# Loading half of the projections' rows one stage earlier, into tiles kept for the second attention

**Profiler page.** The page is one execution under the profiler, slowest core; times in us unless marked ns, Lnnn a source line. Parts: engine busy times, 40 slices in busy tenths (PEclk is TensorE's granted clock), DMA queues, the critical chain, the costliest instruction groups (busy, mean ns, idle before and its releaser), DMA issues. The chain is left out here.

```text
span 3345.8 us, 57650 instructions
## 1 busy us (share of the span) xinstructions
PE 2955.3 (88%) x15511; PEld 2356.0 (70%) x15542; DVE 2409.5 (72%) x4802; ACT 2095.2 (63%) x4247; POOL 1359.2 (41%) x1667
## 2 busy tenths in 40 slices
PE   6848998588899969959999899999999999799677
PEld 4636666476788848748787778888888888687444
DVE  6759999665676657766676279999999999524387
ACT  3448888331566636546666488888888888322254
POOL 4400000513000047236676267777777777331131
PEclk9979999799899989979999999999999999899899
DMA  5776563413887759765656632222233222476200
GB/s 186 242 161 156 143 155 99 125 45 133 268 267 261 230 161 295 192 168 150 184 159 187 216 99 80 82 92 94 93 93 94 84 81 65 161 241 205 73 22 29
DMA packets 403247, 490.88 MB, mean 147 GB/s; under 512 B 36388, under 2 KB 251828, under 8 KB 403092
## 3 DMA queue, kind: packets, MB, share of 16 engines
q1 hardware_dynamic: 391140, 440.31, 44.3%
q0 software_dynamic: 11952, 48.78, 4.1%
HBM read 312.69 MB, written 176.31 MB: 146 GB/s over the span
## 5 line engine op out<-in xcount | busy, mean ns | idle before, releaser
L2808 POOL TENSOR_SCALAR h_probs<-h_exp,h_rowsum_inv 128x512 f32<-128x512 f32 x512 | 357.5, 698 | 273.9 <-PE h_pT L2656 256.4
L2736 DVE TENSOR_REDUCE h_neg_max<-h_scores 128x1 f32<-128x512 f32 x512 | 349.7, 683 | 141.6 <-PE h_scores L2648 141.2
L2698 ACT ACTIVATE h_exp<-h_scores,h_neg_max 128x512 f32<-128x512 f32 x512 | 356.2, 696 | 108.5 <-DVE h_neg_max L2736 100.6
L2749 DVE TENSOR_TENSOR h_probsT_lo<-h_pT,h_probsT_hi 128x512 fp32r<-128x512 f32 x512 | 348.8, 681 | 0.0
L2795 POOL TENSOR_TENSOR n_lo<-n_raw,n_hi 128x512 fp32r<-128x512 f32 x248 | 320.4, 1292 | 0.0
L2656 PE MATMUL h_pT<-ident,h_probs 128*128 128x128 f32 x2048 | 306.2, 272 | 0.9 <-POOL h_probs L2808 0.8
L2656 PEld LDWEIGHTS h_pT<-ident,h_probs 128*128 128x128 f32 x2048 | 252.9, 139 | 70.0 <-POOL h_probs L2808 2.4
L2707 ACT CAST h_probsT_hi<-h_pT 128x512 fp32r<-128x512 f32 x512 | 301.2, 588 | 0.9 <-PE h_pT L2656 0.9
L2402 PE MATMUL g_pQ<-g_w_hi,g_x 128*128 (+1 forms) x640 | 268.2, 419 | 29.1 <-DMA g_x<-xq 19.8
L2402 PE MATMUL g_pQ<-g_w_lo,g_x 128*128 (+1 forms) x640 | 255.1, 399 | 0.0
L2669 PE MATMUL h_pO<-h_probsT_hi,n_hi 128*128 128x512 f32 x512 | 244.3, 477 | 0.0
(11 more groups left out here) (419 smaller groups left out, 8430.2 us busy)
## 6 DMA issues: line engine op xcount, KB each, us to landing
e_w_raw<-in_w SPq DMA_DIRECT2D x24, 1792.0 KB
lnT<-g_out SPq DMA_DIRECT2D x160, 256.0 KB, 2.3
n_raw<-lnT SPq DMA_DIRECT2D x64, 512.0 KB, 5.3
e_w_raw<-in_w SPq DMA_DIRECT2D x24, 896.0 KB
b_q_stack<-qk SPq DMA_DIRECT2D x64, 256.0 KB
b_k_stack<-qk SPq DMA_DIRECT2D x64, 256.0 KB
xq<-f_out SPq DMA_DIRECT2D x16, 1024.0 KB, 6.8
g_x<-xq SPq DMA_DIRECT2D x64, 256.0 KB, 3.3
```

Source lines behind the costliest of these rows:

```text
L2698: nc.scalar.activation(Pr[:, r % 4], pS[r % 2][:], ACT.Exp, bias=nmax[:, r % 4:r % 4 + 1], accum_out=rsum[:, r % 4:r % 4 + 1]).then_inc(ex ...
L2736: v.tensor_reduce(nmax[:, r % 4:r % 4 + 1], pS[r % 2][:], axis=AX, op=ALU.max, negate=True).then_inc(nmax_done.sem, 1)
L2749: v.tensor_tensor(PTl[:, br * HPG + h, :, bass.ts(q, P)], pT[r % 4][:], PTh[:, br * HPG + h, :, bass.ts(q, P)], ALU.subtract).then_inc(lo_ ...
L2808: nc.gpsimd.tensor_scalar(Pn[:, r % 4], Pr[:, r % 4], rinv[:, r % 4:r % 4 + 1], 1.0, ALU.mult, ALU.mult).then_inc(norm_done.sem, 1)
```

**Timings so far.**

| what | number |
|---|---|
| median of three runs | 3331.55 us |
| profiled execution, its own time | 3347.56 us |
| its span | 3345.8 us |
| granted TensorE clock, mean | 0.956 |
| TensorE busy | 2955.3 us (88%) |
| one chunk on VectorE, its last four instructions and the clamp | 0.69 + 0.69 + 0.69 + 1.23 + 2.29 = 5.6 us |
| last chunk of the combining stage done | 1455.56 us |
| low parts of the first weight group complete | 1467.70 us |

**Computes.**

```python
x = x + jnp.tanh(g_ffn[0]) * _L0_ffn_ref(_layernorm(x, axis=-1), ...)
...
ln_out = _ln(hidden_states, ln_w, ln_b)
q = _fp8_linear_pertensor(ln_out, wq, wq_scale, q_in_scale).reshape(b, s, g, hpg, d)
q = _ln(q, qln_w, qln_b)
k = _fp8_linear_pertensor(ln_out, wk, wk_scale, k_in_scale).reshape(b, s, g, d)
k = _ln(k, kln_w, kln_b)
v = _fp8_linear_pertensor(ln_out, wv, wv_scale, v_in_scale).reshape(b, s, g, d)
core = _gqa(q, k, v).reshape(b, s, nh * d)
qx = _fp8_linear_pertensor(ln_out, wqx, wqx_scale, qx_in_scale).reshape(b, s, g, hpg, d)
...
xout = _gqa(qx, kx, vx).reshape(b, s, nh * d)
```

**Change tried.** Eight of the sixteen row tiles of the first kind are loaded during the combining stage, four each at the end of its steps 10 and 14, into a tile that becomes the high parts of the attention's second operand set. The projections load only the other eight, and issue the second group's weights after the first four of these. The list of chunks takes them a step sooner, with one in the last step. To make room, the normalised rows are kept in a ring of 12 tiles instead of 16, the fp8 magic numbers lie in the tile of the centred weights, and some tiles are declared in another order.

```diff
-    CHUNKS_AT = (0, 0, 0, 1, 0, 1, 1, 1, 1, 2, 1, 2, 1, 2, 1, 2)
+    CHUNKS_AT = (0, 0, 0, 1, 1, 1, 1, 1, 1, 1, 2, 1, 2, 1, 2, 1)
+    LOADS_AT = (10, 14)
+    XN_RING = 12
...
-        XN = m.sb("xnorm", [P, NT, D])
+        XN = m.sb("xnorm", [P, XN_RING, D])
...
-        Mg = m.sb("magic", [P, NV, S], BF16)
+        Mg = W2[:].rearrange("p a c -> p (a c)").bitcast(BF16).rearrange("p (v c) -> p v c", v=NV)
...
                 for c in chunks_at(r - 2):
                     store_xq(c)
+                if r in LOADS_AT:
+                    for n in range(S // P):
+                        load_x(sp, t, carry, carry.hi[1][:, LOADS_AT.index(r) * (S // P) + n], 0,
+                               LOADS_AT.index(r) * (S // P) + n)
...
             def norm(n):
                 act.wait_ge(rs_done, n // 2 + 1)
+                if n >= XN_RING:
+                    act.wait_ge(xt_done, ((n - XN_RING) // (S // P) + 1) * KT)
...
-        Xs = m.sb("x", [P, KT, T], F32R)
+        Xs = m.sb("x", [P, NT - SLOTS, D], F32R)
+        x_tile = [carry.hi[1][:, r] for r in range(SLOTS)] + [Xs[:, r - SLOTS] for r in range(SLOTS, NT)]
...
-            for r in range(NT):
-                for h in range(2):
-                    sp.wait_ge(carry.xq_stored[h], 16 * 2 * (r // 4 + 1))
-                x_load(0, r)
-            w_load(1)
+            for r in range(SLOTS, NT):
+                load_x(sp, t, carry, x_tile[r], 0, r)
+                if r == SLOTS + S // P - 1:
+                    w_load(1)
...
+        self.hi_second = m.sb("hi_second", [P, SLOTS, S], F32R)
+        self.x_in = [m.sem(f"x_in{j}") for j in range(NT)]
+        self.hi = [None, self.hi_second]
...
-        self.hi = m.sb("hi", [P, 2, SLOTS, S], F32R)
+        self.hi[0] = m.sb("hi_first", [P, SLOTS, S], F32R)
...
+def load_x(sp, t, carry, dst, kind, r):
+
+
+    if kind == 0:
+        for h in range(2):
+            sp.wait_ge(carry.xq_stored[h], 16 * 2 * (r // (S // P) + 1))
+    sp.dma_start(dst.rearrange("p (k c) -> p k c", k=KT).bitcast(F32),
+                 t["xq"][kind].rearrange("(k p) t -> p k t", p=P)[:, :, bass.ts(r, P)]).then_inc(carry.x_in[r], 16)
```

More of the change, by code:

```diff
@@ L1812, in combine_norm @@
         Wr = carry.w_raw
+        Out = m.sb("out", [P, 2, NV, S])
+        Ko = m.sb("kx_out", [P, 2, HC, P])
+        Vo = m.sb("vx_out", [P, 2, CG])
+        X = m.sb("x1", [P, 4, D])
+        X2 = m.sb("x2", [P, 4, D])
+        Wh = m.sb("w_hi", [P, 4, KT, CG], F32R)
         W2 = m.sb("w_centred", [P, 2, CG])
         wsum = m.sb("w_sum", [P, 2, HC])
-        Wh = m.sb("w_hi", [P, 4, KT, CG], F32R)
         Wl = m.sb("w_lo", [P, 4, KT, CG], F32R)
@@ L1826, in combine_norm @@
         Nr = m.sb("normed", [P, 2, CG])
-        Ko = m.sb("kx_out", [P, 2, HC, P])
-        Vo = m.sb("vx_out", [P, 2, CG])
-        XN = m.sb("xnorm", [P, NT, D])
+        XN = m.sb("xnorm", [P, XN_RING, D])
         idx = m.sb("row_of", [P, TOPK, NT], U32)
-        X = m.sb("x1", [P, 4, D])
         Yr = m.sb("routed", [P, 4, TOPK, D])
         s1 = m.sb("s1", [P, D])
-        X2 = m.sb("x2", [P, 4, D])
         st = m.sb("bnstat", [P, 6])
@@ L1846, in combine_norm @@
         Yb = m.sb("y", [P, 2, NV, S], BF16)
-        Mg = m.sb("magic", [P, NV, S], BF16)
-        Out = m.sb("out", [P, 2, NV, S])
+        Mg = W2[:].rearrange("p a c -> p (a c)").bitcast(BF16).rearrange("p (v c) -> p v c", v=NV)
         pX = [m.ps(f"pX{j}", [P, S]) for j in range(2)]
@@ L2049, in norm @@
                 act.wait_ge(rs_done, n // 2 + 1)
-                nc.scalar.activation(XN[:, n], X2[:, n % 4], ACT.Identity, bias=nbias[:, n:n + 1],
+                if n >= XN_RING:
+                    act.wait_ge(xt_done, ((n - XN_RING) // (S // P) + 1) * KT)
+                nc.scalar.activation(XN[:, n % XN_RING], X2[:, n % 4], ACT.Identity, bias=nbias[:, n:n + 1],
                                      scale=srow[:, n:n + 1]).then_inc(xn_done, 1)
@@ L2139, in to_fp8 @@
             def to_fp8(c):
-                y, magic = Yb[:, c % 2], Mg[:]
+                y, magic = Yb[:, c % 2], Mg
                 dve.wait_ge(y_done, c + 1)
+                if c == 0:
+                    dve.wait_ge(wk_lo, 2 * KT)
                 v.tensor_scalar(y, y, FP8_MAX, -FP8_MAX, ALU.min, ALU.max).then_inc(q_link, 1)
@@ L2217, in x_transpose @@
                 for q in range(S // P):
-                    last = nc.tensor.transpose(pX[c % 2][:, bass.ts(q, P)], XN[:, b * (S // P) + q, bass.ts(k, P)],
+                    last = nc.tensor.transpose(pX[c % 2][:, bass.ts(q, P)], XN[:, (b * (S // P) + q) % XN_RING, bass.ts(k, P)],
                                                g["ident"][:])
@@ L2302, in l1_projections @@
         w_link, r_link = m.sem("w_link"), m.sem("r_link")
-        x_in = [m.sem(f"x_in{j}") for j in range(NT)]
+        x_in = carry.x_in
         stored, v_stored = m.store_sems("stored"), m.store_sems("v_stored")
@@ L2327, in w_load @@
                 sp.dma_start(Wr[:], t["w_qkv"].rearrange("(k p) c -> p k c", p=P)[:, :, bass.ds(cg * CG, CG)]).then_inc(w_in, 16)
-            def x_load(kind, r):
-                sp.dma_start(Xs[:, :, bass.ts(r, P)].bitcast(F32),
-                             t["xq"][kind].rearrange("(k p) t -> p k t", p=P)[:, :, bass.ts(r, P)]).then_inc(x_in[r], 16)
-            for r in range(NT):
-                for h in range(2):
-                    sp.wait_ge(carry.xq_stored[h], 16 * 2 * (r // 4 + 1))
-                x_load(0, r)
-            w_load(1)
+            for r in range(SLOTS, NT):
+                load_x(sp, t, carry, x_tile[r], 0, r)
+                if r == SLOTS + S // P - 1:
+                    w_load(1)
             for h in range(2):
@@ L2347, in loads @@
                     sp.wait_ge(mm.sem, mm.done(i * NT + r))
-                    x_load(seg + 1, r)
+                    load_x(sp, t, carry, x_tile[r], seg + 1, r)
             def store(seg, i, r):
@@ L2397, in products @@
                     lo = Wl[:, bass.ds(i % 2, 1), k].rearrange("p a c -> p (a c)")
-                    tok = bass.ts(r, P)
-                    pairs = [(Xs[:, k, tok], hi), (Xs[:, k, tok], lo)]
+                    x = x_tile[r][:, bass.ts(k, P)]
+                    pairs = [(x, hi), (x, lo)]
                     for j, (lhsT, rhs) in enumerate(pairs):
@@ L2463, in next_hi @@
                     act.wait_ge(carry.raw_in[0], LOADS * 16)
-                    nc.scalar.copy(carry.hi[:, 0, slot], carry.raw[:, 0, slot]).then_inc(carry.op_hi.sem, 1)
+                    nc.scalar.copy(carry.hi[0][:, slot], carry.raw[:, 0, slot]).then_inc(carry.op_hi.sem, 1)
             scale(0, 0)
@@ L2544, in next_lo @@
                     pool.wait_ge(carry.op_hi.sem, carry.op_hi.part(0, k))
-                    nc.gpsimd.tensor_tensor(carry.lo[:, 0, slot], carry.raw[:, 0, slot], carry.hi[:, 0, slot],
+                    nc.gpsimd.tensor_tensor(carry.lo[:, 0, slot], carry.raw[:, 0, slot], carry.hi[0][:, slot],
                                             ALU.subtract).then_inc(carry.op_lo.sem, 1)
@@ L2645, in scores @@
                 lhs, rhs, tok = Q_ + br * HPG + h, K_ + br, bass.ts(q, P)
-                nc.tensor.matmul(pS[r % 2][:], Hi[:, gb, lhs, tok], Hi[:, gb, rhs], start=True, stop=False)
-                nc.tensor.matmul(pS[r % 2][:], Hi[:, gb, lhs, tok], Lo[:, gb, rhs], start=False, stop=False)
-                nc.tensor.matmul(pS[r % 2][:], Lo[:, gb, lhs, tok], Hi[:, gb, rhs], start=False,
+                nc.tensor.matmul(pS[r % 2][:], Hi[gb][:, lhs, tok], Hi[gb][:, rhs], start=True, stop=False)
+                nc.tensor.matmul(pS[r % 2][:], Hi[gb][:, lhs, tok], Lo[:, gb, rhs], start=False, stop=False)
+                nc.tensor.matmul(pS[r % 2][:], Lo[:, gb, lhs, tok], Hi[gb][:, rhs], start=False,
                                  stop=True).then_inc(s_done.sem, 1)
@@ L2667, in values @@
                     pe.wait_ge(o_scaled.sem, o_scaled.free(nh))
-                vh, vl = Hi[:, gb, V_ + br, bass.ts(k, P)], Lo[:, gb, V_ + br, bass.ts(k, P)]
+                vh, vl = Hi[gb][:, V_ + br, bass.ts(k, P)], Lo[:, gb, V_ + br, bass.ts(k, P)]
                 nc.tensor.matmul(pO[h][:], vh, PTh[:, br * HPG + h, k], start=(k == 0), stop=False)
@@ L2686, in operand_hi @@
                 buffers_free(act, n, k)
-                nc.scalar.copy(Hi[:, gb, slot], Raw[:, gb, slot]).then_inc(op_hi.sem, 1)
+                nc.scalar.copy(Hi[gb][:, slot], Raw[:, gb, slot]).then_inc(op_hi.sem, 1)
             def operands(i, r):
@@ L2794, in operand_lo @@
                 buffers_free(pool, n, k)
-                nc.gpsimd.tensor_tensor(Lo[:, gb, slot], Raw[:, gb, slot], Hi[:, gb, slot],
+                nc.gpsimd.tensor_tensor(Lo[:, gb, slot], Raw[:, gb, slot], Hi[gb][:, slot],
                                         ALU.subtract).then_inc(op_lo.sem, 1)
```

**Estimate beforehand.** The prediction took two hand-overs, the combining stage's end and the projections' start, to bound the kernel where the change acts; terms of 20.6 us, less 2 us, left 18.5 us, for 3313 us, range 3305 to 3324.

**Outcome.** The edit hardly moved the run time (-0.41%).

The changed kernel takes 3320.66 us, the median of six runs (3317.6 to 3323.75), beside 3332.09 us (3330.67 to 3338.02) for the kernel before in the same comparison. The ratio is 0.9959 with a 95% interval of 0.9949 to 0.9969: 0.41% less, which of 3332.09 us is 13.7 us (10.3 to 17.0).

What follows compares the result with a forecast made beforehand.

Steps and rivals of the forecast that it cites:

- its largest term, 9.1 us: Start of the projections: second group's weights, issued after four loads not sixteen, land before ScalarE asks, saving 9.1 us.
- the terms, 20.6 us and 2 us off: Whole change: savings 5.6 + 2.1 + 2 + 9.1 + 1.8 = 20.6 us, less 2 us for added loads.
- The matmuls at the lower clock after the pause: Projections, after the stall: removing it also saves about 1.8 us of matmuls at the lower clock.
- 5.6 us for one chunk less in the last step: Combining stage's tail: one chunk in the last step, not two, takes 5.6 us of VectorE off.
- 2.1 us for squares no longer held up by a second scaling on ScalarE: Combining stage's tail: last squares no longer wait behind the second chunk's scaling, saving 2.1 us more.
- credited with 2 us: Start of the projections: rows already loaded let TensorE start before 1465.28, worth only about 2 us.
- the slow matmuls would pass sooner: Start of the projections: half-speed matmuls pass sooner with early rows, most of that term's about 2 us.
- 2 us for 2 MB of loads in the combining stage: Combining stage: 2 MB of added loads on DMA engines 0.74 busy cost 2 us.
- The strongest way to a slower kernel: Combining stage: early loads delay context loads and V and K stores, steps grow 2 to 3 us, weights late; about 3338 us.
- unchanged as forecast: Attention and all behind it: the time should not change.

**Why the direction was right and the size too large.**

**The main cause.** The kernel became faster because the second group's weights now arrive about when ScalarE asks for them (it waits 0.27 us). In the kernel before they stood in one in-order queue behind sixteen row loads, which took 15 us to issue; ScalarE waited 11.31 us for them with the squares of TensorE's finished products behind that wait, and TensorE paused 9.06 us before the fifth row tile. Moving that one issue behind the fourth load in the kernel before, and nothing else, took the time to 0.9965 of the kernel before (0.9953 to 0.9977), where the whole change reaches 0.9959 (0.9949 to 0.9969), and the fifth row tile from 27.2 to 17.2 us after the first scaling, the first instruction of the projections. The forecast named this as its largest term, 9.1 us.

The Trainium skill, page "DMA: Bandwidth & Descriptors", section "Anatomy of one DMA — SWDGE (gpsimd) path", says that DMA engines do not wait on semaphores, and that any such wait happens on the issuing sequencer before dispatch. The trace agrees, for transfers that SyncE issues: in the kernel before with the weights moved behind four loads, the queue stood still from 1446.47 to 1448.04, until the first group's last scaling had ended at about 1448.0, and the twelve loads behind the weights waited as well, though the data of eight of them had long been on its way to DRAM (the last of their stores was issued at 1407.33).

**The size.** I forecast 18.5 us less (the terms, 20.6 us and 2 us off, give 18.6); the ratio gives 13.7 us (10.3 to 17.0), the medians 11.4 us. From the combining stage's first product to the fifth row tile the traces give 282.4 - 270.2 = 12.2 us: 4.1 us from the combining stage's tail and 8.6 us from the first scaling to the fifth row tile, less 0.35 us at the hand-over between the stages and 0.2 us in the combining stage itself. The matmuls at the lower clock after the pause were some 1.7 us more: the fifth row tile's eight matmuls took 3.57 us in the kernel before (1484.60 to 1488.17) and 1.82 us in the changed one (1462.20 to 1464.02).

**The tail of the combining stage was over-counted.** The tail is the stretch from TensorE's last large product to the last fp8 chunk. I took 5.6 us for one chunk less in the last step and 2.1 us for squares no longer held up by a second scaling on ScalarE, 7.7 us in all. The traces give 18.2 - 14.1 = 4.1 us, and 0.35 us of it are lost at the hand-over: the first scaling of the projections came 1.87 us after the last chunk before and 2.22 us after it now. The chunk was worth its 5.6 us. The 2.1 us turned into a loss of 1.6 us: the wait of TensorE after its last product grew from 5.69 to 7.24 us. The step that failed was to take the tail by itself: the chunk taken out of the last step made the step before it one of two chunks, VectorE was busy with it until 1431.8, and the last squares, begun at 1428.94, had to wait there for their sums. With one chunk in each of the last three steps the tail was 9.1 us, but the product before it ended 5.4 us later. To the last chunk, counted from the stage's first product, kernels with four steps of two chunks took 253.0 to 253.5 us and kernels with three 249.4 to 250.0 us. So the list is worth about 4 us in the traces, by one such step fewer, and not by which step is last. That the number of these steps is the reason rests on eight traces of three lists and on the reading of one such step, and is argued more than shown; in the timed runs the intervals of the kernels with and without the new list overlap (0.9968 and 0.9959, 0.9965 and 0.9957).

**The early rows were credited with 2 us, and the traces show none.** They start TensorE 4.9 us after the first scaling, not 7.9 us, and this was right. But the first four row tiles then take 13.7 us, where the kernel with only the weights moved takes 9.4 us: TensorE catches up with the low parts of the first group and waits 1.83 us for them, and its matmuls are at full speed only 10.2 us after the first of them, where in the kernel with only the weights moved it is 4.4 us. (With early rows it was 8.0 to 10.2 us in five traces, without them 4.4 to 6.0 us in three.) I had argued the opposite, that the slow matmuls would pass sooner. With the weights moved in both and the old list in both, the kernel with early rows reached the fifth row tile after 274.0 us and the one without after 272.6 us; with the new list in both it was 270.2 and 269.2 us. The timed runs can't tell these apart (0.9968 and 0.9965, 0.9959 and 0.9957). On their own, with the weights last and the old list, the early rows are worth 0.24% (ratio 0.9976, 0.9966 to 0.9985), and what the trace shows for it is the shorter queue ahead of the weights: the wait for them is 3.82 us.

On the pace of these matmuls the traces show two levels. In the kernel before, with a granted clock of 0.50 (1.2 GHz) from 1466 to 1470, the starts of matmuls with 512 columns are 0.43 us apart; with a granted clock of 1.00 (2.4 GHz) from 1471.5 to 1475 they are 0.23 us apart. The Trainium skill, page "TensorE: Matmul & The Clock Gate", section "Wait — 56ns, not 53.3ns?", gives a start-to-start of exactly N / 1.2 GHz when cold, 426.7 ns for 512 columns; by that, the trace agrees at the lower level.

**Contention was over-counted.** I took off 2 us for 2 MB of loads in the combining stage. In a stretch of 50 us that holds the first four early loads the DMA engines went from 0.74 to 0.87 busy, over the whole stage from 0.79 to 0.84, and the stage took 235.4 us to the end of its last product, against 235.2 us. Beside the kernel with the new list and no early rows (235.0 us) that is 0.4 us. With the old list the early loads went with a last product 1.1 to 1.8 us later (236.5 and 237.0 us, without them 235.2 and 235.4 us), but the last chunk ended no later (253.0 and 253.5 us, without them 253.3 and 253.5 us). The strongest way to a slower kernel, steps growing by 2 to 3 us each, did not come about.

**What stays open.** From the fifth row tile to the attention's first product it was 448.4 us in the one trace of the kernel before and 440.4 to 445.2 us in the seven others, the changed kernel's 441.5 us. The clock accounts for about 1.7 us. The rest is of the size by which these seven differ among themselves, and I attribute it to nothing. From the attention's first product to the end the two kernels took 1412.8 and 1413.6 us, unchanged as forecast. How far the clock itself would have risen sooner without the 1.83 us wait was not tried.

**What to carry to other kernels.**

When a load that gates a whole engine stands behind many that nobody needs yet, move its issue first: one line gave here most of what a new tile layout, early loads and another list of chunks were built for. A stall that one reordering removes can't be removed twice, so parts of a change that each shorten the same wait are not added up, but tried alone. And a shorter last step of a pipeline counts only with the step before it: count what is done from the stage's start to its end.

**What the runs showed that I had not expected.**

- An earlier start gave nothing back. TensorE began 3 us sooner after the first scaling, ran in fits behind the weights' low parts, and was at full speed 10.2 us after its first matmul instead of 4.4 us.
- ScalarE's wait reaches TensorE only in part. In the changed kernel it waits 0.27 us for the weights; with their issue moved behind all row loads it waits 3.64 us, and the fifth row tile begins 19.4 instead of 18.6 us after the first scaling. In the kernel before a wait of 11.31 us put it at 27.2 us.
- With the same code ahead of it, the combining stage began at 1202.2 us in one trace and at 1187.7 to 1192.2 us in seven others. A comparison of spans would have made the change worth 28.5 us (3345.8 against 3317.3), more than twice what the timed runs show.
